# Attention's row maxima split by GpSimd, and sums and maxima turned in the ring of score banks

### What is the reference?

```python
def _layernorm(x, axis=-1, eps=1e-05):
    m = jnp.mean(x, axis=axis, keepdims=True)
    v = jnp.var(x, axis=axis, keepdims=True)
    return (x - m) / jnp.sqrt(v + eps)
...
        ct_q = x @ Wd_q_w + Wd_q_b
        qt_c = heads(ct_q @ Wu_q_w + Wu_q_b)
        qt_r = heads(_rope(ct_q @ Wq_r_w + Wq_r_b, cos, sin))
        query = qt_c + qt_r
        ct_kv = x @ Wd_kv_w + Wd_kv_b
        kt_c = heads(ct_kv @ Wu_k_w + Wu_k_b)
        kt_r = heads(_rope(x @ Wk_r_w + Wk_r_b, cos, sin))
        key = kt_c + kt_r
        value = heads(ct_kv @ Wu_v_w + Wu_v_b)
        attn = jnp.einsum('bhqd,bhkd->bhqk', query, key) / scale
        attn = jax.nn.softmax(attn, axis=-1)
        out = jnp.einsum('bhqk,bhkd->bhqd', attn, value)
        out = out.transpose(0, 2, 1, 3).reshape(b, s, d_model)
        return out @ Wo_w + Wo_b
...
        scores = (jnp.tanh(xf @ gate_w.T) + 1.0) * 0.5
        vals, idx = jax.lax.top_k(scores.T, k)
...
        h = jax.nn.gelu(jnp.einsum('knd,nfd->knf', y, fc1s) + b1s, approximate=True)
        o = (jnp.einsum('knf,ndf->knd', h, fc2s) + b2s) * kept_w[:, :, None]
        out = xf.at[flat_idx].add(o.reshape(k * n, d))
...
    xn = _layernorm(x, axis=-1)
    x = x + attention(xn, ...) + experts(xn, ...)
```

### What does the change do?

- VectorE keeps only the maxima, the reciprocals of the sums, and `turn` and `out`. The side banks carry only maxima, `turn` and `out`.
- The split of the maxima is done by GpSimd before they are turned: three bf16 parts are written beside each other (`nsplit`), TensorE turns all three with three bf16 matmuls against an identity into one bank of the score ring, and ScalarE copies the bank to the tile from which the transfer to the extra rows starts. It stands at slot 27 of a group.
- The turned sums also go into a bank of the score ring (slots 6 and 22). ScalarE copies the bank to a tile of its own, VectorE takes the reciprocal three slots later, GpSimd multiplies.
- Maxima run eight instead of seven slots ahead, and each slot has at most one.
- ScalarE runs one small exponential ahead of attention.

```diff
@@ -99,7 +99,7 @@
 RING = 4 // PAIRS_KT
 BEFORE_TILE = (0, 2)
 MAXES = G4 * QT
-AHEAD = 7
+AHEAD = 8
 SCORES = (0, 1, 2)
 PVB = 3
 SIDE = (4, 6)
@@ -107,27 +107,47 @@
 def side_stream(g, first, last):
-    seq = [] if last and g == NG - 1 else [("max", n, 1) for n in range(AHEAD, MAXES)] + [("neg",)]
+    seq = [] if last and g == NG - 1 else [("max", n, 1) for n in range(AHEAD, MAXES)]
     if not (last and g >= NG - 2):
-        seq = seq[:-1] + [("max", 0, 2), ("max", 1, 2)] + seq[-1:] + [("max", n, 2) for n in range(2, AHEAD)]
+        seq += [("max", n, 2) for n in range(AHEAD)]
+    assert len(seq) <= SLOTS
     extra = {}
-    if not (first and g == 0):
-        extra[6] = ("norm", 1)
-    extra[22] = ("norm", 0)
     if g == 0 and not first:
         extra |= {9: ("turn", 0), 13: ("out", 0), 18: ("turn", 1), 26: ("out", 1)}
     if last and g == NG - 1:
-        extra |= {10: ("turn early",), 20: ("norm", 0), 23: ("turn", 0), 26: ("out half", 0), 27: ("out half", 1), 29: ("out early",)}
-        del extra[22]
-    out = []
-    pace = max(1.0, len(seq) / SLOTS)
-    at = 0
-    for slot in range(SLOTS):
-        upto = min(len(seq), int(pace * (slot + 1) + 1e-6))
-        out.append(([extra[slot]] if slot in extra else []) + seq[at:upto])
-        at = upto
-    assert at == len(seq)
-    return out
+        extra |= {10: ("turn early",), 24: ("turn", 0), 27: ("out half", 0), 28: ("out half", 1), 30: ("out early",)}
+    return [([extra[slot]] if slot in extra else []) + seq[slot:slot + 1] for slot in range(SLOTS)]
+def ring_stream(n):
+    uses = {} if n == 0 else {6: ("norm", 2 * n - 1)}
+    if n == B * NG - 1:
+        return uses | {20: ("norm", 2 * n)}
+    return uses | {22: ("norm", 2 * n), 27: ("neg",)}
+def ring_start(n):
+    return 1 + sum(TILES + len(ring_stream(m)) for m in range(n))
+def ring_number(n, tile):
+    return ring_start(n) + tile + sum(2 * slot <= tile for slot in ring_stream(n))
+def ring_use(n, slot):
+    return ring_number(n, 2 * slot) - 1
+def ring_bank(r):
+    last = ring_start(B * NG - 1)
+    if r >= last:
+        return (6, 7, *(SCORES[(last + m + 2) % 3] for m in range(3)))[(r - last) % 5]
+    return SCORES[(r + 2) % 3]
 def uses(first, last):
...
@@ -274,8 +296,9 @@
         nmax = marks[:, 0:2 * MAXES].rearrange("p (c n) -> p c n", c=2)
         rsum = view(2 * 16).rearrange("p (c t h) -> p c t h", c=2, t=4)
-        nrest = view(P)[0:G4 * QT, :]
-        nparts = view(3 * P // 2, BF16)[0:G4 * QT, :].rearrange("p (r q) -> p r q", r=3)
+        nrest = view(MAXES)
+        nsplit = view(3 * MAXES // 2, BF16).rearrange("p (r n) -> p r n", r=3)
+        nparts = view(P // 2, BF16)[0:3 * MAXES, :]
         assert at[0] <= ARENA - 2 * 4096, at[0]
         at[0] = 0
         accb = view(QT * D).rearrange("p (t d) -> p t d", t=QT)
@@ -283,6 +306,8 @@
         O = view(QT * D).rearrange("p (t d) -> p t d", t=QT)
         OT = view(KB * S).rearrange("p (k t) -> p k t", k=KB)
         pvs = view(S).rearrange("p (h q) -> p h q", h=2)
+        turned_sums = view(S).rearrange("p (c n) -> p c n", c=2)
+        assert at[0] <= after_xnT + 2 * 4 * D
         qkb = [qkbuf[:, n, :, :, :] for n in range(2)]
         qkb += [arena[:, ARENA - (2 - n) * 4096:ARENA - (1 - n) * 4096].bitcast(BF16).rearrange("p (o h s) -> p o h s", o=2, h=G4)
...
@@ -446,14 +466,14 @@
                 sp.wait_ge(s["o_done"], e + 2)
                 load_expert(e + 2, e % 2)
-            def load_aug(g, count):
-                sp.wait_ge(s["side_done"], count)
+            def load_aug(g, number):
+                sp.wait_ge(s["exp_done"], number + 1)
                 for part in range(3):
                     sp.dma_start(qkb[g][KROWS + part:KROWS + part + 1, 0, :, :].rearrange("p h (t q) -> p (h t) q", q=P),
-                                 nparts[:, part, :]).then_inc(s["aug_in"], 16)
-            load_aug(0, MAXES + 3)
+                                 nparts[MAXES * part:MAXES * (part + 1), :]).then_inc(s["aug_in"], 16)
+            load_aug(0, 0)
             def load_base(b):
                 sp.dma_start(accb, acc[bass.ds(b * S, S), :].rearrange("(t p) d -> p t d", p=P)).then_inc(s["accb_in"], 16)
@@ -466,9 +486,9 @@
                     if g == 2:
                         load_base(b)
                     if not (last and g == NG - 1):
-                        load_aug((g + 1) % NG, side_base(b) + at_use(("neg",), g, first, last))
+                        load_aug((g + 1) % NG, ring_use(b * NG + g, 27))
                     if not last:
-                        sp.wait_ge(s["sc_ready"], (b * NG + g + 1) * TILES)
+                        sp.wait_ge(s["sc_ready"], ring_start(b * NG + g + 1))
                         load_qk(b + 1, g)
@@ -522,6 +542,7 @@
             pool.wait_ge(s["wtok_done"], 4)
             with nc.allow_non_contiguous_dma(reason="eight scores and two statistics of a token"):
                 nc.gpsimd.dma_start(table[:, D:ROW].rearrange("(t p) e -> p t e", p=P), wtok[:, :, :]).then_inc(s["wcol_out"], 16)
+            nc.gpsimd.tensor_copy(ident_b[:, :], ident).then_inc(s["ident_done"], 1)
             nc.gpsimd.tensor_copy(tiles[:, :, :], ramp[:, 0:NT].unsqueeze(2).broadcast_to([P, NT, HI * E // 2])).then_inc(s["tiles_done"], 1)
             for k in range(8):
                 third_parts(k)
@@ -549,6 +570,27 @@
                 for sl in range(4):
                     nc.gpsimd.indirect_dma_start(got[:, cc, sl, :], None, table,
                                                  bass.IndirectOffsetOnAxis(ap=idx[:, e, sl:sl + 1], axis=0)).then_inc(s[f"got_in{cc}"], 16)
+            def split_maxima(n, count):
+                pool.wait_ge(s["side_done"], count)
+                if n > 0:
+                    pool.wait_ge(s["exp_done"], 1 if n == 1 else ring_use(n - 2, 27) + 1)
+                m = nmax[:, n % 2, :]
+                chain(nc.gpsimd.tensor_copy(nsplit[:, 0, :], m))
+                chain(nc.gpsimd.tensor_tensor(out=nrest, in0=m, in1=nsplit[:, 0, :], op=ALU.subtract))
+                chain(nc.gpsimd.tensor_copy(nsplit[:, 1, :], nrest))
+                nc.gpsimd.tensor_tensor(out=nsplit[:, 2, :], in0=nrest, in1=nsplit[:, 1, :], op=ALU.subtract).then_inc(s["neg_split"], 1)
+            def scale_sums(number):
+                pool.wait_ge(s["inverse_done"], number + 1)
+                n, half = divmod(number, 2)
+                g = n % NG
+                o4 = turned_sums[:, half, :].rearrange("p (t h d) -> p t h d", t=4, h=G4)
+                dst = O[:, half * 4:half * 4 + 4, g * G4 * HD:(g + 1) * G4 * HD].rearrange("p t (h d) -> p t h d", h=G4)
+                nc.gpsimd.tensor_tensor(out=dst, in0=o4[:, :, :, 0:HD], in1=rsum[:, half, :, :].unsqueeze(3).broadcast_to([P, 4, G4, HD]),
+                                        op=ALU.mult).then_inc(s["norm_done"], 1)
             pool.wait_ge(s["tab_out"], 16 * NCH)
             pool.wait_ge(s["wcol_out"], 16)
@@ -579,6 +621,7 @@
                     pool.wait_ge(s["ones_done"], 2)
                     for g in range(2):
                         copy_values(0, g)
+                    split_maxima(0, MAXES)
                 if e == 2:
                     for c in range(2):
                         pool.wait_ge(s[f"qk_out{c}"], 64 * (NCH // 2))
@@ -602,16 +645,24 @@
                 nc.gpsimd.tensor_tensor(out=accb, in0=accb, in1=b_o[:, :].unsqueeze(1).broadcast_to([P, QT, D]),
                                         op=ALU.add).then_inc(s["accb_done"], 1)
-            def values_row(b, first):
-                for g in range(2 if first else 0, NG):
-                    pool.wait_ge(s["pv_ready"], (b * NG + g - 1) * PAIRS_G)
-                    copy_values(b, g)
-                    if g == NG - 1:
+            def attend_row(b, first, last):
+                for g in range(NG):
+                    n = b * NG + g
+                    if 1 <= n < B * NG - 1:
+                        pool.wait_ge(s["pv_ready"], n * PAIRS_G)
+                        copy_values(*divmod(n + 1, NG))
+                    if g == 2:
                         add_bias(b + 1)
-            values_row(0, True)
-            for b in range(1, B):
-                values_row(b, False)
+                    for slot, u in ring_stream(n).items():
+                        if u[0] == "norm":
+                            scale_sums(u[1])
+                    if n < B * NG - 1:
+                        split_maxima(n + 1, side_base(b) + at_use(("max", MAXES - 1, 1), g, first, last))
+            attend_row(0, True, False)
+            for b in range(1, B - 1):
+                attend_row(b, False, False)
+            attend_row(B - 1, False, True)
         @block.scalar
@@ -759,6 +810,19 @@
                     expert(h, cc)
+            def ring_copy(u, r):
+                act.wait_ge(s["sc_ready"], r + 1)
+                if u[0] == "neg":
+                    nc.scalar.activation(nparts, PS[0:3 * MAXES, ring_bank(r), 0:P], ACT.Copy).then_inc(s["exp_done"], 1)
```

(126 more changed lines are left out.)

1 line of the change is left out of this document (removed).

### Where does the old version spend its time?

The page is one execution under the profiler, slowest core; times in us unless marked ns, Lnnn a source line. Parts: engine busy times, 40 slices in busy tenths (PEclk is TensorE's granted clock), DMA queues, the critical chain, the costliest instruction groups (busy, mean ns, idle before and its releaser), DMA issues.

```text
span 1165.4 us, 27190 instructions
## 1 busy us (share of the span) xinstructions
PE 1122.4 (96%) x11842; PEld 528.0 (45%) x11842; DVE 817.3 (70%) x1172; ACT 680.9 (58%) x1257; POOL 190.7 (16%) x145
## 2 busy tenths in 40 slices
PE   6999989999999999999999999999999999999998
PEld 5764446666666633333344333334433333433323
DVE  6478744334433788888887888888788888788802
ACT  4664441111111377777765777776677777577794
POOL 2614653344442100010000001000001000000000
PEclk8999999999999999999999999999999999999999
DMA  7735596777441004133031450330505313011001
GB/s 233 187 135 168 167 262 191 164 158 158 123 109 18 11 11 57 28 67 57 8 51 19 75 93 3 56 57 2 74 21 92 44 15 57 2 39 39 3 2 37
DMA packets 69079, 90.04 MB, mean 77 GB/s; under 512 B 9760, under 2 KB 52256, under 8 KB 68832
## 3 DMA queue, kind: packets, MB, share of 16 engines
q1 hardware_dynamic: 61584, 75.38, 29.6%
q0 software_dynamic: 7376, 12.92, 4.9%
HBM read 58.36 MB, written 29.52 MB: 75 GB/s over the span
## 4 chain that ended last, share of the span: by engine, by line
PE 86%; DVE 10%; ACT 2%; DMA 1%; issue 1%; POOL 0%; SPq 0%; DVEq 0%; ACTq 0%
PE PS L1341 36%; PE PS L1470 18%; PE PS L1447 9%; PE PS L1426 9%; DVE marks L1006 5%; PE PS L1229 3%; PE PS L1397 2%; PE PS L1362 2%; PE PS L1211 1%; PE PS L1414 1%; DVE arena L857 1%; PE PS L1137 1%; ACT expP L781 1%; PE PS L1330 1%; PE PS L1366 1%
## 5 line engine op out<-in xcount | busy, mean ns | idle before, releaser
L1006 DVE TENSOR_REDUCE marks<-PS 128x1 f32<-128x1024 f32 x512 | 604.5, 1218 | 159.4 <-PE PS L1414 88.9
L781 ACT ACTIVATE expP<-PS 128x512 f32<-128x512 f32 x1024 | 531.7, 605 | 223.0 <-PE PS L1341 222.8
L1341 PE MATMUL PS<-arena 96*32 96x512 bf16 (+1 forms) x4096 | 292.3, 380 | 9.2 <-DVE marks L1006 7.3
L1341 PE MATMUL PS<-qkbuf 99*32 99x512 bf16 (+1 forms) x3784 | 272.7, 381 | 7.1 <-DVE marks L1006 5.4
L1470 PE MATMUL PS<-expP,Vg 128*17 128x512 f32 x2048 | 265.4, 592 | 1.9 <-ACT arena L765 1.1
L1341 PEld LDWEIGHTS PS<-arena 96*32 96x32 bf16 (+1 forms) x4096 | 103.5, 95 | 209.9 <-issue 53.0
L1341 PEld LDWEIGHTS PS<-qkbuf 99*32 99x32 bf16 (+1 forms) x3784 | 95.4, 95 | 183.4 <-ACT expP L781 39.6
L754 ACT ACTIVATE arena<-PS,arena 128x512 f32<-128x512 f32 x64 | 43.9, 687 | 181.0 <-PE PS L1426 181.0
L1426 PE MATMUL PS<-arena,expP 128*128 128x512 f32 x256 | 119.5, 592 | 2.2 <-ACT arena L754 2.2
L1447 PE MATMUL PS<-expP,arena 128*128 128x256 f32 x512 | 114.9, 379 | 0.0
L541 POOL COPY Vg<-V 128x544 f32<-128x544 f32 x16 | 10.7, 712 | 605.5 <-PE PS L1470 605.5
(11 more groups left out here) (181 smaller groups left out, 687.4 us busy)
## 6 DMA issues: line engine op xcount, KB each, us to landing
expP<-fc SPq DMA_DIRECT2D x16, 1024.0 KB, 7.5
qkbuf<-qk SPq DMA_DIRECT2D x96, 128.0 KB, 6.2
arena<-qk SPq DMA_DIRECT2D x96, 128.0 KB, 5.5
qk<-arena SPq DMA_DIRECT2D x16, 384.0 KB, 3.8
qk<-arena SPq DMA_DIRECT2D x16, 336.0 KB, 3.2
qkbuf<-x SPq DMA_DIRECT2D x8, 512.0 KB, 8.1
table<-qkbuf POOLq DMA_DIRECT2D x8, 512.0 KB, 7.5
acc<-expP SPq DMA_DIRECT2D x8, 512.0 KB, 2.9
```

Source lines behind the costliest of these rows:

```text
L781: nc.scalar.activation(expP[:, p % RING * PAIRS_KT + i // G4, i % G4, :], PS[:, score_bank(g, tile, last), :], ACT.Exp, scale=SCALE).then_ ...
L1006: return nc.vector.tensor_reduce(nmax[:, which, n], PS[:, bank:bank + 2, :].rearrange("p b k -> p (b k)"), AX.X, ALU.max, negate=True)
L1341: ins = mm(PS[part, bank, :], rows[:, at + part.start:at + part.stop], moving, start=True, stop=True)
```

### What were the times without the change?

| what | before |
|---|---|
| median of 3 runs | 1166.13 us (1165.76 to 1167.39) |
| profiled execution: own time, span | 1167.51 us, 1165.4 us |
| TensorE matmul busy | 1122.4 us (96%) |
| VectorE busy | 817.3 us (70%) |
| ScalarE busy | 680.9 us (58%) |
| GpSimd busy | 190.7 us (16%) |
| chain of waits that ended last | TensorE 86%, VectorE 10%, ScalarE 2% |

### Did it help?

Change in run time: -0.46%.

| | before | changed |
|---|---|---|
| median of 5 runs | 1166.4 us (1165.76 to 1167.47) | 1160.07 us (1157.79 to 1161.67) |
| ratio to before | | 0.9954, interval 0.9935 to 0.9973 |
| profiled execution: own time, span | 1167.51 us, 1165.4 us | 1157.79 us, 1156.0 us |

What follows compares the result with a forecast made beforehand. TensorE was taken to bound the first fifteen groups; -10 us of waits, +1.5 in the ring and +1.2 in the last group sum to -7.3 us, so 1158.8 us, range 1153.5 to 1165.

Steps and rivals of the forecast that it cites:

- 0.7 us off the waits in each of fifteen groups: TensorE's waits for VectorE's maxima: 0.7 us less in each of the first fifteen groups of heads, so 10 us gained.
- Only TensorE's idle time can be won: First fifteen groups: TensorE busy 155.69 of 160 us (680 to 840 us), so only its idle time, about 2.7%, is winnable.
- VectorE's irregular work upsets the side banks: Between maxima: four operations of about 278 ns per split, a reciprocal and 424 ns product per norm upset the alternating pairs.
- It takes the transposes off the side banks: Side banks: the change removes the transposes from them; TensorE still does those of the sums, 16.4 us for 100.
- 1.5 us of new waits in the ring: Ring of three score banks: new waits of 1.5 us over all groups, set against the gain.
- 1.2 us for two more copies in the last group: Last group, without maxima and with ScalarE closest to the limit: two more copies cost 1.2 us.
- The way to the other side: Maxima's way outlasts the group: 0.7 us at fifteen starts, 0.3 us at some 45 insertions, about 1181 us; slower 0.10.

### Why was the prediction right, and what it had wrong?

**Outcome.** The forecast was 1158.8 us within 1153.5 to 1165, faster; measured were 1160.07 us, a gain of 6.3 us where 7.3 were forecast. Direction and size were right. The cause that it named for the gain was wrong in its main step.

**The main cause.** A group of four heads has 32 slots of TensorE's work; in each it may write something into one of two alternating pairs of side banks, which VectorE must have read two uses ago. Below, "fourteen groups" is the stretch from TensorE's first product of exponentials and values to GpSimd's sixteenth copy of values. The kernel before had 33 uses of the side banks in the 32 slots of a group, norms not counted: 32 maxima and the split's turn (the maxima are transposed), which took the place of a maximum at slot 27. So the last slot held two maxima, VectorE had three in a row (3.48 us), and TensorE waited 0.47 and 0.44 us at that boundary, in each of fourteen groups. The change takes the turn out of the side sequence and into the ring, the three banks which the score tiles use one after the other and ScalarE reads; each slot has one maximum, and one wait of 0.32 us is left. That one comes with a condition of the program, in both kernels, by which the first maximum of a group waits for VectorE's last one.

TensorE's waits for maxima in attention fell from 12.7 us (28 waits) to 4.4 us (14). With one maximum left out of the kernel before, so that the last slot had one, and split and norms still VectorE's in the side banks, the waits fell to exactly these 4.4 us in 14, and fourteen groups took 652.4 instead of 670.3 us, where the left-out work is worth 6.1 us.

In the group looked at, the change took 1.13 us from the last step (4.30 us to 3.17) and added 0.49 us to the step with the turn (2.67 us to 3.16, now that no maximum is left out for it): 0.64 us less. The forecast took 0.7 us off the waits in each of fifteen groups (10.5 us, set down as 10); measured are 0.59 us in each of fourteen, 8.3 us.

**"Only TensorE's idle time can be won": right in the main.** Fourteen groups fell from 670.3 to 662.4 us, by 7.9 us: TensorE's idle time from 15.7 to 8.9 us, its busy time by 1.1 us. The fall of the waits for the maxima is 8.3 us.

**"VectorE's irregular work upsets the side banks": wrong as the cause.** VectorE splits the maxima by four operations. With only the first of them left in the kernel before, it took 1165.74 us against 1166.12, and the waits stayed at 12.7 us in 28. With VectorE's work put back into the changed kernel and the turns left in the ring, it took 1160.86 us, against 1160.51 for the changed kernel on the same chip, and fourteen groups took 664.3 us, 1.9 us more than the changed kernel's, while the waits for the maxima stayed at 4.4 us in 14. The work is not free everywhere: with 2.3 us of other work in one gap between two maxima, TensorE waited up to 1.7 us and the kernel took 1179.36 us. The split's 1.14 us in the kernel before were made good before the next maximum came, for which VectorE waited idle for 0.39 us.

**"It takes the transposes off the side banks": right for one of three.** With the split's turn put back beside the maximum of slot 27 (before the third tile of a step), the kernel took 1166.35 us and the waits were 14.1 us: one more use between two maxima makes the next one wait for the maximum just before, 0.68 us in the group looked at, and that wait ended before VectorE's split had held anything up. With both norms (the sums of half a group turned, and VectorE's division) put back there, before the first tile and behind the values, the kernel took 1157.26 us against 1160.51 on the same chip, with the same 4.4 us of waits. The prediction took a norm for the same kind of disturbance as the split; moving the norms lost time.

**"1.5 us of new waits in the ring": right kind, somewhat small.** The norms alone cost 2.2 us of the stretch in the ring (662.4 against 660.2 us). What the maxima's turn costs there no run measured by itself; in the group looked at, its step took 3.16 us with the turn in the ring, against 2.67 us for the step after it: 0.49 us, the turn's own matmuls (0.23 us) included.

**"1.2 us for two more copies in the last group": not there.** The last two groups and the tail took 90.2 us before and 90.1 us after. So no loss shows there; whether the copies are hidden or something else makes up for them, no run separated.

**Left out: the start.** At the same granted clock in the first 50 us (0.86), attention began at 406.1 us instead of 404.9. Two variants of the kernel before began it at 405.4 and 405.6 us at that clock, and the changed kernel with its norms put back at 407.2. So the start costs about 0.5 to 1.2 us, from one profile each; which part of the change costs it wasn't tried. With 1.2 us the sum is 1.2 - 7.9 - 0.1 = -6.8 us, beside a measured 6.3 (5 runs), 3.9 us (1160.51 against 1164.42) and, of that second comparison, 5.6 us where the mean granted clock of both kernels was 0.993. That the forecast came so close is in part luck: the 1.2 us for the last group did not come, and a start that costs about as much was not foreseen. ScalarE's table for the exponential is loaded in an idle stretch in both kernels; the load takes 1283 ns in both. By the Trainium skill, page "ScalarE: Activation LUTs", section "What ACT_TABLE_LOAD costs", a load takes about 1283 ns, and the traces agree.

**The way to the other side did not come.** The forecast's rival was that the longer way of the maxima (GpSimd, TensorE, ScalarE, transfer) ends after the group does. It ended in time: no wait of TensorE in attention for the transfer of the split maxima to the rows of the score operand is in the list of the changed kernel. That ScalarE has to copy a bank before GpSimd can work on it follows from the Trainium skill, page "GPSIMD Engine Reference", section "1. Specifications", by which GpSimd has no access to PSUM; no run here tried it, and all of GpSimd's rows in this trace read SBUF tiles.

**What stays open.** Maxima eight instead of seven slots ahead, and the small exponential ahead of attention, were not tried alone. In the run with one maximum less, 17.9 us fell where the work and the waits explain 6.1 + 8.3 = 14.4 us. TensorE's trace has the other 3.5 us, but not their cause: its busy time fell by 8.6 us (654.60 to 645.96), 2.5 more than the work, and its idle time by 9.3 (15.7 to 6.4), 1.0 more than those waits. A block of eight matmuls that the next follows at once is 0.43 us from it, and one before a wait lasts 0.60; fourteen waits fewer would give 14 x 0.17 = 2.4 us, an estimate. The first maximum's wait for everything before it, 4.4 us in 14, was not taken out in any run. Whether a norm is harmless in the side banks because of its place before the first tile, or because VectorE needs only about 0.7 us for it, was not separated.

### To carry to other kernels

Where two engines exchange buffers in a fixed order, lay out which uses fall into each slot of the bounding engine before looking at anybody's busy time. It is not the number of uses alone that counts: two maxima in one slot, each 1.2 us of VectorE's time, cost 0.6 us more of waits in each group (0.47 + 0.44 against 0.32), while two norms in a group, also uses beyond the 32 slots, brought none, and 0.87 us of VectorE's work could be taken out of the same period for nothing. A small job that is moved to another queue takes its turn there, so move only those whose place costs a wait, and try them one at a time: here the maxima's turn was worth moving (with it back between two maxima the whole gain was gone), and moving the norms cost 2.2 us. Look also at what a wait that is left waits for: here it was a condition of the program. Where the start of a kernel varies by more than the effect, compare a stretch that doesn't include it.

### What did the runs show of the hardware?

- The granted clock of the first 50 us differed between executions of nearly the same start: 0.86, 0.93 or 0.97, with attention starting at 404.9 to 407.2, 403.2 to 403.5 and 401.3 us. From 50 to 400 us it was 1.00 in each profile. The stretch of fourteen groups was 662.4 us in both profiles of the changed kernel.
- On GpSimd the product on 128 x 256 fp32 took 622 ns, on VectorE 424 to 430 ns; on 128 x 32 the difference and the cast took 246 and 212 ns against 190 and 170 ns. So on these small tiles GpSimd took a quarter to a half longer than VectorE.
